# Two low parts of tables moved from VectorE to GpSimd in the first pass, with two reorderings

**Profile.** One profiled execution on the slowest core, in us unless ns is written; L12 is line 12 of the kernel. 1 busy time (PEld: TensorE's weight loads), 2 busy tenths in 40 slices (PEclk: granted clock), 3 DMA queues, 4 the chain that ended last, 5 costly groups with the idle time before them and its releaser, 6 DMA issues.

```text
span 374.4 us, 15211 instructions
## 1 busy us (share of the span) xinstructions
PE 342.4 (91%) x6472; PEld 328.7 (88%) x6472; DVE 243.7 (65%) x308; ACT 147.2 (39%) x305; POOL 248.8 (66%) x265
## 2 busy tenths in 40 slices
PE   0459689899999999999999999999999999999996
PEld 0449677899899997999889998999999998999996
DVE  4459758795647916697457926697467926796133
ACT  2255545533434414523335225523335315523431
POOL 6768777777777777777777776777767776770000
PEclk9977989999999999999999999999999999999999
DMA  7975649434223333333233432332232432220000
GB/s 184 251 182 167 175 110 282 146 108 105 72 77 93 98 86 91 76 87 99 64 93 84 105 85 72 88 87 91 71 86 80 109 82 60 49 51 5 0 2 1
DMA packets 20608, 36.05 MB, mean 96 GB/s; under 512 B 7699, under 2 KB 9491, under 8 KB 20597
## 3 DMA queue, kind: packets, MB, share of 16 engines
q1 hardware_dynamic: 12260, 18.84, 18.5%
q0 software_dynamic: 8192, 16.79, 17.9%
q10 hardware_dynamic: 144, 0.26, 0.5%
HBM read 35.87 MB, written 0.01 MB: 96 GB/s over the span
## 4 chain that ended last, share of the span: by engine, by line
PE 81%; DMA 6%; DVE 4%; issue 4%; POOL 2%; SPq 2%; ACT 0%; DVEq 0%; POOLq 0%
PE oh_ps L672 38%; PE work_ps L698 12%; PE work_ps L745 11%; PE tr_ps L683 6%; PE work_ps L787 5%; DMA emb<-table 4%; DVE onehot L526 3%; PE work_ps L710 3%; DMA emb<-table,ids_sb 2%; POOL emb L315 2%; SPq L240 1%; PE work_ps L727 1%; PE work_ps L719 1%; PE oh_ps L787 1%; PE work_ps L723 1%
## 5 line engine op out<-in xcount | busy, mean ns | idle before, releaser
L315 POOL DMA_INDIRECT emb<-table,ids_sb x256 | 247.9, 968 | 86.8 <-issue 74.6
L526 DVE TENSOR_TENSOR onehot<-ids_b,rows_ps 125x1024 fp32r<-125x1024 int32 (+1 forms) x160 | 189.8, 1242 | 26.0 <-PE oh_ps L672 18.1
L672 PE MATMUL oh_ps<-onehot,hi 125*128 125x256 f32 x656 | 169.4, 296 | 20.9 <-issue 14.2
L672 PE MATMUL oh_ps<-onehot,lo 125*128 125x256 f32 x656 | 165.0, 289 | 0.0
L672 PEld LDWEIGHTS oh_ps<-onehot,hi 125*128 125x128 f32 x656 | 129.4, 197 | 23.4 <-issue 15.2
L672 PEld LDWEIGHTS oh_ps<-onehot,lo 125*128 125x128 f32 x656 | 129.9, 198 | 0.0
L377 ACT ACTIVATE emb_t<-oh_ps 128x256 f32<-128x256 f32 x80 | 51.1, 641 | 106.8 <-PE oh_ps L672 106.8
L698 PE MATMUL work_ps<-emb_t 128*32 128x26 f32 x4096 | 53.5, 194 | 4.1
L698 PEld LDWEIGHTS work_ps<-emb_t 128*32 128x32 f32 x4096 | 45.6, 108 | 12.3 <-issue 8.5
L566 DVE SCALAR_TENSOR_TENSOR top_in<-work_ps,top_in 128x512 fp32r<-128x512 f32 x14 | 9.7, 689 | 56.2 <-ACT top_in L420 56.2
L393 ACT ACTIVATE emb_t<-tr_ps 128x512 f32<-128x512 f32 x64 | 43.4, 748 | 0.9 <-PE tr_ps L683 0.9
(11 more groups left out here) (108 smaller groups left out, 237.9 us busy)
## 6 DMA issues: line engine op xcount, KB each, us to landing
ids_b<-ids_t SPq DMA_DIRECT2D x39, 256.0 KB
emb<-table,ids_sb POOLq DMA_INDIRECT x256
emb_t<-table SPq DMA_DIRECT2D x3, 448.0 KB
dense_sb<-dense_t SPq DMA_DIRECT2D x8, 128.0 KB
emb<-table SPq DMA_DIRECT2D x2, 448.0 KB
gram<-table SPq DMA_DIRECT2D x2, 448.0 KB
pairs<-table SPq DMA_DIRECT2D x2, 448.0 KB
pairs<-w SPq DMA_DIRECT2D x1, 768.0 KB, 4.9
```

The lines of the kernel that those rows point to most:

```text
L315: pool.indirect_dma_start(emb[:, i, s, :], None, tables[t], bass.IndirectOffsetOnAxis(ap=ids_sb[:, i, t:t + 1], axis=0),).then_inc(gathere ...
L526: dve.tensor_tensor(onehot[:, n % ONEHOT_BUFFERS, 0:h, :], ids_b[0:CHUNK_ROWS, u, :].unsqueeze(1).to_broadcast([CHUNK_ROWS, h, PAIR]), row ...
L672: mm = pe.matmul(oh_ps[u % 2][:, 0, :], part[:, CHUNK_BASE[u] + chunk, :], onehot[:, (HALVES * u + s) % ONEHOT_BUFFERS, c, :], start=chunk ...
```

**Starting point.**

| | before |
|---|---|
| median time, us | 376.91 |
| the profiled execution's own time, us | 376.2 |
| its span in the profile, us | 374.4 |
| TensorE matmul busy | 342.4 us, 91% |
| VectorE busy | 243.7 us, 65% |
| ScalarE busy | 147.2 us, 39% |
| GpSimd busy | 248.8 us, 66% |
| mean granted TensorE clock | 0.982 |

**Reference program.**

```python
e = jnp.stack([tbl_t[ids[:, t]] for t in range(26)], axis=1)        # 2048 x 26 x 128
combined = jnp.concatenate([dense_output[:, None, :], e], axis=1)    # 27 slots
interactions = jnp.einsum('bfd,bgd->bfg', combined, combined)
z = jnp.concatenate([dense_output, interactions[:, iu, ju]], axis=1) # upper triangle, 351 pairs
h = jnp.concatenate([z, r_dense_output], axis=1)
h = jnp.maximum(h @ W_top1 + b_top1, 0.0)
h = jnp.maximum(h @ W_top2 + b_top2, 0.0)
y = h @ W_top3                                                       # 2048 x 1, f32
```

**Modification.** The low parts of units 8 and 9 are made by GpSimd, behind its gathers (1, 2) and (1, 3) of the first pass, and counted by a semaphore of their own, for which the one-hots of units 8 and 9 and the load of W_top2 now wait. VectorE makes unit 2's one-hots ahead of the low parts of tables 3 and 4, and ScalarE takes unit 0's result ahead of the high part of table 4. The ids of units 4 and 5 (k = 2) and of 6 and 7 (k = 3) are sent for behind table 6 rather than behind tables 3 and 5.

```diff
--- before.py
+++ after.py
@@ -78,6 +78,9 @@
 
 IN_EMB, IN_EMB_T = 2, 3
 OWN_HOMES = IN_EMB + IN_EMB_T
+LO_ON_POOL = {8: 2, 9: 3}
+LO_ON_DVE = ONE - len(LO_ON_POOL)
+IDS_BEHIND = {1: (1,), 6: (2, 3), 7: (4,)}
 
 
 TURNS_ACT, TURNS_DVE = [n for n in range(NT) if n % 2 == 0], [n for n in range(NT) if n % 2]
@@ -180,6 +183,7 @@
         columns_made = sem("columns_made")
         hi_made = sem("hi_made")
         lo_made = sem("lo_made")
+        pool_lo_made = sem("pool_lo_made")
         w1_summed = sem("w1_summed")
         w_hi_made = sem("w_hi_made")
         w_lo_made = sem("w_lo_made")
@@ -258,12 +262,12 @@
                 load_table(u)
                 if u == 2:
                     load_ids(1, 1)
-                if u % 2 and u + 1 < ONE:
-                    spread_ids(0, (u + 1) // 2)
+                for k in IDS_BEHIND.get(u, ()):
+                    spread_ids(0, k)
             load_dense(0)
             sp.wait_ge(onehot_ready, 2 * HALVES)
             spread_ids(1, 0)
-            sp.wait_ge(lo_made, ONE)
+            sp.wait_ge(pool_lo_made, len(LO_ON_POOL))
             sp.dma_start(w2_raw, w2.rearrange("(k p) n -> p k n", p=P)).then_inc(w2_ready, 16)
 
             for g in range(NG):
@@ -316,6 +320,12 @@
                         emb[:, i, s, :], None, tables[t],
                         bass.IndirectOffsetOnAxis(ap=ids_sb[:, i, t:t + 1], axis=0),
                     ).then_inc(gathered[i][g], 16)
+
+            def pool_lo(u):
+                place = slice(CHUNK_BASE[u], CHUNK_BASE[u] + CHUNKS[u])
+                pool.wait_ge(hi_made, u + 1)
+                pool.tensor_tensor(lo[:, place, :], raw[u], hi[:, place, :].bitcast(f32), ALU.subtract)\
+                    .then_inc(pool_lo_made, 1)
 
             def after_unit(b, u):
                 pool.wait_ge(onehot_used, b * UNIT_HALVES + HALVES * (u + 1))
@@ -344,6 +354,9 @@
                     pool.wait_ge(lo_made, OWN_HOMES)
                     pool.sem_inc(gather_begun, 1)
                 gather(1, g)
+                for u in LO_ON_POOL:
+                    if LO_ON_POOL[u] == g:
+                        pool_lo(u)
             pool.wait_ge(ids_ready[0], 32)
             for g in range(NG):
                 after_unit(0, (6, 7, 8, 9)[g])
@@ -420,10 +433,11 @@
                 act.activation(h1_parts(f)[0], work_ps[H1_BANK[f]].rearrange("p (a n) -> p a n", a=2), ACT.Relu)\
                    .then_inc(h1_hi_made, 1)
 
-            for u in range(OWN_HOMES):
+            for u in range(IN_EMB_T + 1):
                 table_hi(u)
             act.wait_ge(lo_made, IN_EMB_T)
             take_onehot(0, 0)
+            table_hi(4)
             take_slots(0, 0, 0)
             take_slots(0, 0, 1)
             take_onehot(0, 1)
@@ -581,7 +595,10 @@
 
 
             def first_onehot(u):
-                dve.wait_ge(lo_made, u + 1)
+                if u < LO_ON_DVE:
+                    dve.wait_ge(lo_made, u + 1)
+                else:
+                    dve.wait_ge(pool_lo_made, u + 1 - LO_ON_DVE)
                 make_table(0, u)
 
             make_table(0, 0)
@@ -589,12 +606,12 @@
             table_lo(0)
             table_lo(1)
             table_lo(2)
+            first_onehot(2)
             table_lo(3)
             table_lo(4)
-            first_onehot(2)
             for u in range(3, ONE):
                 first_onehot(u)
-                if u + 2 < ONE:
+                if u + 2 < LO_ON_DVE:
                     table_lo(u + 2)
             dve.wait_ge(w_hi_made, 1)
             dve.tensor_tensor(w2_sb[1][:, :, :], w2_raw, w2_sb[0][:, :, :].bitcast(f32), ALU.subtract)\
```

**Effect.** Slower: a run takes 0.78% more time than it did.

The changed kernel takes 379.81 us (median of 10 runs, 378.6 to 381.46) against 376.7 us for the kernel before (10 runs): ratio 1.0078, 95% interval 1.006 to 1.0096. It is 3.1 us slower. The profiled span grew from 374.4 to 377.8 us.

What follows compares the result with a forecast made beforehand. Two chains, VectorE's last one-hots and GpSimd's gathers, were taken to set the end. GpSimd's +5.2 - 1.0 - 0.4 = +3.8 us, partly absorbed in queueing, became +2.7 us: 379.6 us, range 376.3 to 382.3.

Steps and rivals of the forecast that it cites:

- The sum on GpSimd: GpSimd's row of gathers, first pass: +5.2 us of subtracts, less 1.0 and 0.4 us, makes +3.8 us.
- an earlier start of the row: GpSimd's row of gathers: later ids bring table 4 in sooner, so it starts perhaps 1 us sooner.
- fewer gathers beside a VectorE subtract: GpSimd, gather at 46.82 us: no longer beside a VectorE subtract, it gives back 0.4 us (1.34 against 0.94 us).
- The absorption: Fortieth gather, 9.02 us to land: its queueing absorbs some of GpSimd's +3.8 us delay, leaving +2.7 us in all.
- when the first pass ends: First pass, last one-hot: halves land near 55 and 56.4 us, so the gram products start about 3 us late.
- Two chains that end nearly together: End of first pass: VectorE's one-hots to gram products (55.57 us), and GpSimd's gathers to transposes (67.53 us), leave nearly together.
- Unit 2's earlier halves: TensorE near 26 us, ahead of both chains: they save some 1.5 us, which is lost.

**Why the forecast of a 2.7 us loss held, and which steps of it did not.**

**The main cause.** The two subtracts were put in front of gathers that GpSimd was already issuing without a break. With both low parts back on VectorE and the rest of the change kept, the kernel took 375.17 us; with the larger one alone on GpSimd, one group of four gathers earlier, 377.16 us; with both 379.81 us. So 4.6 us of loss come from 2.37 + 2.89 us of subtracts, and the rest of the change gives 1.6 us back. The way from the row to the end is the fortieth gather of the kernel, on which the second pass waits: with both low parts back on VectorE it is issued at 57.22 us, in the changed kernel at 61.68 us, 4.5 us later. (In the changed kernel TensorE comes to it just as late by another way, through the last one-hot, which waits for the second subtract.)

**Time, right, in part by luck.** Forecast were 379.6 us within 376.3 to 382.3, 2.7 us more than before; measured were 379.81 us, 3.1 us more than the 376.7 us of the kernel before. Two terms of the sum were off and nearly cancelled, as the next two paragraphs say.

**The sum on GpSimd, right in kind, slightly high.** The forecast counted +5.2 us of subtracts, estimated at 2.3 and 2.9 us from one short instruction; they took 2.37 and 2.89 us. The gathers behind them move by a little less, 5.0 us, since the gap around a subtract is shorter (0.16 us behind it for the 0.30 between gathers). The forecast took off 1.0 us for an earlier start of the row (measured 1.2 us: 25.23 for 26.44 us; ScalarE could begin table 4's high part at 21.79 for 23.33 us, a start that waits for the table's arrival in both kernels) and 0.4 us for fewer gathers beside a VectorE subtract (measured 0.6 us). The fortieth gather, on which the next pass waits, was issued 3.2 us later, not 3.8. The Trainium skill, "GPSIMD Engine Reference", section 3.1, puts an fp32 add of two tensors with 2048 elements on GpSimd at 1.96 times VectorE's time; these traces agree, with 2.37 us against 1.22 us (1.94 times) for the subtract of a table of 1000 rows.

**The absorption, wrong.** The forecast took 1.1 us off the gather's 3.8 us, to come to 2.7 us, for a delay that would vanish in the queueing of the fortieth gather. The gather came 3.2 us later and the kernel took 3.1 us more, so next to nothing was absorbed. The shift was forecast 0.6 us too large and the absorption 1.0 us too large, and what is left of the two is the forecast's error of 0.4 us. How long the gather took to land can't be seen in the changed kernel, as nobody waited for it.

**The step that failed: when the first pass ends.** The forecast had the last one-hot's halves ready near 55 and 56.4 us and the gram products 3 us late. The one-hot was somewhat sooner (54.3 and 55.7 us), and unit 9's first multiplication came 3.0 us later than before (54.34 for 51.32 us), but the gram products 5.0 us (near 60.6 for 55.57 us). The missing term is TensorE's clock: behind 4.26 us of idle time it was granted 1.2 GHz, and unit 9 took 4.63 us against 2.39 us in the next pass, the transposes 1.66 against 0.88 us. The kernel before had the lower clock for part of this stretch too, so against it the term is 2.0 us: from unit 9's first multiplication to the gram products 6.21 us for 4.25 us. With the wait filled in part by 56 other transposes the stretch from the end of table 9's low part to the end of the pass fell from 7.85 to 5.3 us. At the end of the second pass's second group of transposes 3.3 of the 5.0 us are left (71.49 for 68.19 us): 0.4 us went in the stretch before, and TensorE came so late that its 1.01 us wait for the fortieth gather was gone, with 1.2 us saved there.

**Two chains that end nearly together, right; the row of gathers is enough for the loss.** With the two subtracts moved one group of gathers earlier the first pass ends 5 us sooner, and the kernel still took 380.48 us, now with waits of 1.77 and 1.52 us for gathered rows. My view after the trace, that the last one-hot and the clock behind it carried the loss, fell with that run, though its fortieth gather also came 1.7 us later than the changed kernel's. Over the six profiled executions (all kernels but the one with 56 transposes, one execution each) the kernel's own time is the issue of the fortieth gather plus 317.2 to 318.1 us, for issues from 57.22 to 63.34 us: 317.7 us for the kernel before, 317.9 us for the changed one. Filling the wait with 7 wide matmuls, which gave 1.2 us back at the end of the first pass, left 379.56 us, which can't be told from 379.81. So the lower clock is real, but adds little to what the late gathers cost anyway. Whether a last one-hot as late as this would cause the loss by itself, with no gather late, was not tried.

**Unit 2's earlier halves: as forecast, their gain on TensorE is lost in the changed kernel.** VectorE now makes unit 2's one-hots ahead of two low parts, for which the forecast had TensorE some 1.5 us sooner. It comes to the transposes behind unit 2 at 25.55 us instead of 30.41 us, 4.9 us sooner, and stands idle for 8 us later on in the same pass. The rest of the change does gain 1.6 us, and the row of gathers moves by nearly as much: with no subtract in it the fortieth gather is issued at 57.22 us, 1.2 us sooner than before. How much of that belongs to the ids sent for later, and how much to the reordering, was not tried.

**What to carry to other kernels.**

An engine that is busy for 66% of the span can still be the one that has no room: look at the gaps between its instructions in the stretch where work is to be added (here 0.30 us between gathers, with no longer pause once the second group had begun), and at what the last of them releases. Work moved there costs nearly its full length if a chain runs through that row (here 4.6 us of kernel time for 5.3 us of subtracts), and half as fast an engine makes it twice as long. When another chain is then left waiting, add the clock that TensorE loses in the wait, but ask whether that cost is hidden behind the first chain before trying to win it back.

**What the runs showed that I had not expected.**

A loop can be too long by little. With 56 more transposes in the loop's body, skipped in all passes but the first, the kernel took 479.63 us; with 7 wide matmuls in the same places 379.56 us. Most of the difference sits behind the jump back to the loop's start, in stalls of TensorE of up to 6.95 us that add up to 81.1 us. The two fillings differ in the number of instructions and in their kind, and no length in between was tried.

VectorE's subtracts of two SBUF operands hold up GpSimd's gathers by more than the 0.4 us that the forecast read from one of them. The timeline of the changed kernel, VectorE and GpSimd:

```profile
33.08 1.22 DVE L553 TENSOR_TENSOR lo<-gram,hi 125x1024 fp32r<-125x1024 f32 x1
34.21 4.61 DVE L540 TENSOR_TENSOR onehot<-ids_b,rows_ps 125x1024 fp32r<-125x1024 int32 x4
...
33.27 1.84 POOL L319 DMA_INDIRECT emb<-table,ids_sb  x1 [0.30 <-issue]
35.42 0.94 POOL L319 DMA_INDIRECT emb<-table,ids_sb  x1 [0.30 <-issue]
```

A gather that starts beside a subtract takes 1.84 us, one beside the one-hots, whose second operand lies in PSUM, 0.94 us. With GpSimd's two subtracts one group of gathers earlier, VectorE's subtract for W_top2 met one of the gathers ahead of the fortieth, which then took 1.98 us. The Trainium skill, "SBUF — State Buffer", section "Who interferes with whom", says that a VectorE instruction with two SBUF inputs contends with a GpSimd instruction that reads SBUF, and one with at most one SBUF input, outside its two-port modes, does not; the rows agree with both.
